# An attention and conditional-convolution kernel: a 3x3 layer in five steps of taps, shorter work ahead of the first scores, and new tables of places

## The diff under test

The nine taps are done in five steps instead of six: three vertical neighbours pair columns 0 and 1 (four steps read hpad: three pairs and the single tap in row 2, column 2), and the fifth step reads a new tile, hrow, made by two transfers from hpad, which pairs the taps of rows 0 and 1 in column 2. The host lays the weights out to match. The first scores wait for 8 row maxima of tiles instead of 13; 9 are done ahead and 4 more are put beside the usual ones at steps 1, 2, 3 and 7 of the first section. The first image is normalised and split in halves of 512 places. The last block's softmax sums are inverted by halves straight from PSUM, and the last projection follows half by half; the last tile of results goes into o instead of waiting for a y buffer. The batch-norm constants are computed later, and the tables of places are new.

```diff
-TAPS = 6
+TAPS = 5
-PLACES = {1: [("qk", 0, 6)], 2: [("proj", -1, 0)], 3: [("row", 0, 1)], 4: [("gna", 1, 0), ("proj", -1, 1)],
-          5: [("gnb", 1, 0), ("qk", 0, 7)], 8: [("proj", -1, 2)], 9: [("proj", -1, 3)], 10: [("router", -1, 0)], 11: [("row", 0, 2)],
-          12: [("qk", 1, 0)], 15: [("qk", 1, 1)], 16: [("qk", 1, 2)], 19: [("v", 1, 0), ("row", 0, 3), ("v", 1, 1), ("v", 1, 2)],
-          21: [("v", 1, 3)], 22: [("qk", 1, 3)], 24: [("v", 1, 4)], 25: [("v", 1, 5)], 26: [("v", 1, 6)], 27: [("row", 1, 0)],
-          28: [("v", 1, 7)], 29: [("qk", 1, 4)], 30: [("qk", 1, 5)]}
-HALVES = {2: [("z", 0, 0)], 4: [("z", 0, 1), ("conv1", -1, 0)], 5: [("conv2a", -1, 0), ("conv2", -1, 0), ("z", 0, 2)],
+PLACES = {0: [("qk", 0, 6)], 2: [("proj", -1, 0)], 3: [("row", 0, 1)], 4: [("gna", 1, 0)], 5: [("gnb", 1, 0)], 6: [("proj", -1, 1)],
+          7: [("qk", 0, 7)], 8: [("proj", -1, 2)], 9: [("proj", -1, 3)], 10: [("router", -1, 0)], 11: [("row", 0, 2)],
+          12: [("qk", 1, 0)], 15: [("qk", 1, 1)], 16: [("qk", 1, 2)], 17: [("v", 1, 0)], 18: [("v", 1, 1)],
+          19: [("row", 0, 3), ("v", 1, 2)], 21: [("v", 1, 3)], 22: [("qk", 1, 3)], 24: [("v", 1, 4)], 25: [("v", 1, 5)],
+          26: [("v", 1, 6)], 27: [("row", 1, 0)], 28: [("v", 1, 7)], 29: [("qk", 1, 4)], 31: [("qk", 1, 5)]}
+HALVES = {2: [("z", 0, 0)], 3: [("z", 0, 1)], 4: [("conv1", -1, 0)], 5: [("conv2a", -1, 0), ("conv2", -1, 0), ("z", 0, 2)],
...
 AHEAD = 5
-FIRST_PAIRS = 8 + AHEAD
+EXTRA = (1, 2, 3, 7)
+FIRST_PAIRS = 8 + AHEAD - len(EXTRA)
-WORK = {1: [("qk", 0, 6)], 2: [("proj", -1, 0)], 3: [("row", 0, 1), ("stats", 1, 0), ("stats", 1, 1), ("recip", -1, 3), ("gna", 1, 0)],
-        4: [("proj", -1, 1), ("gnb", 1, 0)], 7: [("qk", 0, 7)], 8: [("proj", -1, 2)], 9: [("proj", -1, 3)],
...
+WORK = {0: [("qk", 0, 6)], 2: [("proj", -1, 0)], 3: [("stats", 1, 0), ("row", 0, 1), ("stats", 1, 1), ("gna", 1, 0)],
+        5: [("gnb", 1, 0), ("recip", -1, 3)], 6: [("proj", -1, 1)], 7: [("qk", 0, 7)], 8: [("proj", -1, 2)], 9: [("proj", -1, 3)],
...
-LOADS = {2: [("v1", 0, 0)], 17: [("xin", 2, 0)], 21: [("xin", 2, 1), ("xin", 2, 2)], 29: [("xin", 2, 3)]}
+LOADS = {9: [("xin", 2, 0)], 14: [("xin", 2, 1), ("v1", 0, 0)], 17: [("xin", 2, 2)], 21: [("h", -1, 0)], 28: [("xin", 2, 3)]}
...
+            def copy_h(i):
+                sp.wait_ge(read["conv1"], i + 1)
+                sp.dma_start(hrow[own(0), :], hpad[own(0), 0:PAD]).then_inc(hrow_loaded, 16)
+                sp.dma_start(hrow[own(1), 0:PAD - PW], hpad[own(0), PW:PAD]).then_inc(hrow_loaded, 16)
...
+                    if kind == "conv2":
+                        pe.wait_ge(hrow_loaded, 32 * i + 32)
-                    for tap in (range(3) if kind == "conv2a" else range(3, 6)):
-                        dy, dx = tap % 3, 2 * (tap // 3)
+                    for tap in (range(4) if kind == "conv2a" else (4,)):
+                        dy, dx = ((0, 0), (1, 0), (2, 0), (2, 2), (0, 2))[tap]
+                        source = hpad if kind == "conv2a" else hrow
...
-            pe.wait_ge(max_read, 2 * FIRST_PAIRS)
+            job("row", 0, 0, [], S[:, 1, 0, :])
+            pe.wait_ge(max_read, 2 * 8)
             pe.wait_ge(consts_set, CONSTS_SET)
             scores(0, 0)
...
-            for c in range(CC):
-                normalise(0, c)
+            for hf in range(NH):
+                for c in range(CC):
+                    nc.scalar.activation(x_hi[:, c, px(hf)], xin[:, c, px(hf)], ACT.Identity, bias=gbi[:, c:c + 1], scale=gsc[:, c:c + 1])
+                    nc.scalar.activation(xin[:, c, px(hf)], xin[:, c, px(hf)], ACT.Identity, bias=gbi[:, c:c + 1],
+                                         scale=gsc[:, c:c + 1]).then_inc(xn_ready if hf else x0_ready, 1)
...
                     if f >= YBUF:
-                        wait(dve, y_stored[f - YBUF], 16 * i + 16)
+                        if not (isinstance(i, int) and i == B - 1):
+                            wait(dve, y_stored[f - YBUF], 16 * i + 16)
...
+            def normalise_last(n):
+                f, part = BLOCKS - 1, slice(HALF // 2 * n, HALF // 2 * n + HALF // 2)
...
+                nc.vector.reciprocal(rz[:, f % 2, part], MS[:, 0, part]).then_inc(rz_ready, 1)
```

More of the change, by code:

```diff
@@ L97 @@
[L97 to L105, removed]
@@ L108 @@
-LOADS = {2: [("v1", 0, 0)], 17: [("xin", 2, 0)], 21: [("xin", 2, 1), ("xin", 2, 2)], 29: [("xin", 2, 3)]}
+EXTRA = (1, 2, 3, 7)
+FIRST_PAIRS = 8 + AHEAD - len(EXTRA)
+WORK = {0: [("qk", 0, 6)], 2: [("proj", -1, 0)], 3: [("stats", 1, 0), ("row", 0, 1), ("stats", 1, 1), ("gna", 1, 0)],
+        5: [("gnb", 1, 0), ("recip", -1, 3)], 6: [("proj", -1, 1)], 7: [("qk", 0, 7)], 8: [("proj", -1, 2)], 9: [("proj", -1, 3)],
+        10: [("router", -1, 0), ("gates", -1, 0)], 11: [("row", 0, 2)], 14: [("qk", 1, 0)], 15: [("qk", 1, 1)], 16: [("qk", 1, 2)],
+        18: [("row", 0, 3)], 19: [("recip", 0, 0)], 22: [("qk", 1, 3), ("recip", 0, 1)],
+        27: [("row", 1, 0), ("recip", 0, 2), ("conv3", -1, 0), ("conv3", -1, 1)], 29: [("qk", 1, 4)],
+        31: [("qk", 1, 5), ("conv3", -1, 2), ("conv3", -1, 3)]}
@@ new lines @@
+ACT_WORK = {7: [("normal", 1, 0)], 9: [("normal", 1, 1)], 10: [("product", -1, 0), ("product", -1, 1)], 13: [("product", -1, 2)],
+            14: [("product", -1, 3)], 15: [("product", -1, 4)], 16: [("product", -1, 5)], 18: [("product", -1, 6), ("product", -1, 7)]}
+POOL_WORK = {5: [("deviations", 1, 0)], 6: [("affine", 1, 0)], 9: [("norm", -1, 3), ("split", 1, 0)],
+             11: [("gates", -1, 0), ("split", 1, 1), ("mix", -1, 1)], 14: [("mix", -1, 2)], 15: [("mix", -1, 3)], 16: [("mix", -1, 4)],
+             17: [("mix", -1, 5)], 18: [("mix", -1, 6), ("mix", -1, 7)], 23: [("norm", 0, 0)], 25: [("norm", 0, 1)], 31: [("norm", 0, 2)]}
@@ L168, in build @@
         hpad = sb("hpad", [P, PAD + 2])
+        hrow = sb("hrow", [P, PAD])
         h2 = sb("h2", [P, HALF])
@@ L202, in build @@
         norm_loaded = sem("norm_loaded")
+        gavg_loaded = sem("gavg_loaded")
+        x0_ready = sem("x0_ready")
+        x0_split = sem("x0_split")
         wqkv_loaded = sem("wqkv_loaded")
@@ L206, in build @@
         dve_set = sem("dve_set")
+        bn_set = sem("bn_set")
         w_hi_ready = sem("w_hi_ready")
@@ L213, in build @@
         v1_loaded = sem("v1_loaded")
+        hrow_loaded = sem("hrow_loaded")
         rows_loaded = sem("rows_loaded")
@@ L302, in all_jobs, with result @@
             return [j for n in range(STEPS) for j in PLACES.get(n, []) + (HALVES.get(n // BATCH, []) if n % BATCH == BATCH - 1 else [])]
+        def result(i, f):
+            return o[:, 0, px(0)] if isinstance(i, int) and (i, f) == (B - 1, 3) else y[:, f % YBUF, :]
         def borrows(kind, f):
@@ L315, in sections, with fills_at @@
             section(B - 1, False, True)
-        def fill_at(i, n, last):
-            b, m = divmod(n + 8 + AHEAD, 8)
-            return None if last and b >= BLOCKS else (i + b // BLOCKS, b % BLOCKS, m)
+        def fills_at(i, n, first, last):
+            t = FIRST_PAIRS + n + sum(p < n for p in EXTRA) if first else 8 + AHEAD + n
+            tiles = range(t, t + 1 + (first and n in EXTRA))
+            return [(i + t // 32, t % 32 // 8, t % 8) for t in tiles if not (last and t >= 32)]
         def own(a):
@@ L434, in section @@
                             load_v1(i + di)
+                        if kind == "h" and not first:
+                            copy_h(i + di)
                 if first:
@@ L449, in _ @@
                 sp.dma_start(ex[:, e, :], experts[:, e, :]).then_inc(ex_loaded[e], 16)
-            for f in range(6):
+            for f in range(4):
                 dup(0, f)
@@ L453, in _ @@
             rows(0, 0)
+            for f in range(4, 6):
+                dup(0, f)
             for f in range(4):
@@ L461, in _ @@
             section(B - 1, False, True, False)
+            copy_h(B - 1)
             for f in range(4):
@@ L543, in _ @@
                 pool.wait_ge(consts_set, count)
+            pool.wait_ge(bn_set, 1)
+            nc.gpsimd.tensor_tensor(bn_rs[:, :], bn_var[:, :], neghalf[:, :], ALU.pow).then_inc(bn_pow, 1)
             def section(i, first, last):
@@ L597, in job @@
                     p, isq, hf = f // 4, f % 4 // 2, f % 2
-                    if f == 0:
+                    if f == 0 and isinstance(i, int) and i == 0:
+                        pe.wait_ge(dve_set, 1)
+                        pe.wait_ge(x0_split, 2)
+                    elif f == 0:
                         pe.wait_ge(xsplit_ready, 2 * i + 2)
-                        if isinstance(i, int) and i == 0:
-                            pe.wait_ge(dve_set, 2)
+                    elif f == 1 and isinstance(i, int) and i == 0:
+                        pe.wait_ge(xsplit_ready, 2)
                     col = (0 if isq else C) + p * P
@@ L620, in job @@
                     hf, oc = f // CC, f % CC
-                    if oc == 0 and at_end and hf == 1:
-                        pe.wait_ge(o_last_norm, 1)
```

(125 more changed lines are left out.)

26 lines of the change are left out of this document (11 added, 15 removed).

## The program it belongs to

```python
# layer 0, for each image: attention over the 1024 places, 4 heads of 64 channels
xn   = group_norm(x, 32 groups)
q, k, v = split(qkv_w @ xn + qkv_b)
attn = softmax(q^T k / 8)                      # 1024 x 1024 for each head
x    = x + proj_w @ (v attn^T) + proj_b
# layer 1, for each image: convolutions with weights mixed from 8 experts
rw   = sigmoid(mean(x) @ router_w.T + router_b)
w1, w2, w3 = sums over the experts, weighted with rw
h    = relu(bn(conv1x1(x, w1)))                # 256 -> 64 channels
h    = relu(bn(conv3x3(h, w2, padding=1)))     # 64 -> 64 channels
out  = relu(bn(conv1x1(h, w3)) + x)            # 64 -> 256 channels
```

## The kernel as it stood

| | |
|---|---|
| median of 3 runs | 2053.33 us (2052.08 to 2059.14) |
| the profiled execution's own time | 2058.66 us |
| its span | 2056.9 us |
| mean granted TensorE clock | 0.989 |
| PE busy | 1891.7 us, 92% |
| POOL busy | 1453.5 us, 71% |
| ACT busy | 1089.9 us, 53% |
| DVE busy | 1042.4 us, 51% |

### Its profile

One profiled execution on the slowest core, in us unless ns is written; L12 is line 12 of the kernel. 1 busy time (PEld: TensorE's weight loads), 2 busy tenths in 40 slices (PEclk: granted clock), 3 DMA queues, 4 the chain that ended last, 5 costly groups with the idle time before them and its releaser, 6 DMA issues.

```text
span 2056.9 us, 28956 instructions
## 1 busy us (share of the span) xinstructions
PE 1891.7 (92%) x8388; PEld 1073.6 (52%) x8388; DVE 1042.4 (51%) x1812; ACT 1089.9 (53%) x1498; POOL 1453.5 (71%) x829
## 2 busy tenths in 40 slices
PE   4999999999999999999999999999999999999986
PEld 4555555555555555555555555555555555555542
DVE  5546455454544546455364554545455364554514
ACT  3545546555465555646455465564655546455452
POOL 3667768677686776857767587776868758677582
PEclk9999999999999999999999999999999999999998
DMA  3112322223232222322223222232322223222132
GB/s 90 46 49 62 108 83 73 82 62 92 86 88 76 59 86 82 97 77 74 80 61 107 77 77 82 62 92 87 87 82 56 83 82 97 77 68 70 57 103 82
DMA packets 94113, 161.58 MB, mean 79 GB/s; under 512 B 25600, under 2 KB 26368, under 8 KB 94080
## 3 DMA queue, kind: packets, MB, share of 16 engines
q1 hardware_dynamic: 94080, 161.17, 26.9%
HBM read 101.61 MB, written 17.04 MB: 58 GB/s over the span
## 4 chain that ended last, share of the span: by engine, by line
PE 78%; issue 7%; DVE 6%; ACT 5%; POOL 2%; DMA 1%; DVEq 0%; ACTq 0%; SPq 0%; POOLq 0%
PE PV L722 22%; PE SB L582 13%; PE MS L688 10%; PE S L706 9%; PE S L709 8%; PE SB L626 5%; PE SB L662 4%; DVE K L959 2%; POOL psum_p L556 2%; PE SB L671 1%; PE SB L649 1%; PE MS L616 1%; DVE mx L922 1%; ACT Q L810 1%; ACT hpad L840 1%
## 5 line engine op out<-in xcount | busy, mean ns | idle before, releaser
L556 POOL TENSOR_TENSOR psum_p<-psum_p,prob 128x1024 f32<-128x1024 f32 x384 | 914.2, 2381 | 197.5 <-ACT prob L795 178.6
L922 DVE TENSOR_REDUCE mx<-MS 128x1 f32<-128x512 f32 x998 | 641.8, 685 | 597.3 <-PE MS L688 589.3
L795 ACT ACTIVATE prob<-S 128x1024 f32<-128x1024 f32 x512 | 519.5, 1023 | 301.3 <-PE S L709 297.8
L722 PE MATMUL PV<-prob,V 128*64 128x512 f32 x2048 | 475.6, 607 | 0.0
L706 PE MATMUL S<-Q,K 128*128 128x512 f32 x1024 | 445.0, 435 | 13.0 <-ACT prob L795 10.0
L709 PE MATMUL S<-Q,K 128*128 128x512 f32 x1024 | 402.1, 393 | 0.0
L688 PE MATMUL MS<-K,Q 128*128 128x512 f32 x998 | 336.8, 405 | 34.1 <-ACT zrow L828 11.9
L722 PEld LDWEIGHTS PV<-prob,V 128*64 128x64 f32 x2048 | 137.4, 138 | 259.9 <-issue 229.7
L706 PEld LDWEIGHTS S<-Q,K 128*128 128x128 f32 x1024 | 192.5, 188 | 152.4 <-issue 86.8
L688 PEld LDWEIGHTS MS<-K,Q 128*128 128x128 f32 x998 | 184.8, 187 | 123.4 <-DVE mx L922 52.2
L513 POOL TENSOR_TENSOR mix<-mix,ex 128x768 f32<-128x768 f32 x90 | 165.0, 1833 | 74.7 <-ACT ex L856 72.8
(11 more groups left out here) (153 smaller groups left out, 1804.8 us busy)
## 6 DMA issues: line engine op xcount, KB each, us to landing
ex<-in_experts_dram SPq DMA_DIRECT2D x122, 384.0 KB, 3.5
xin<-in_x_dram SPq DMA_DIRECT2D x64, 256.0 KB, 3.0
K<-K SPq DMA_DIRECT2D x128, 128.0 KB, 2.3
Q<-Q SPq DMA_DIRECT2D x128, 128.0 KB, 2.2
x<-in_x_dram SPq DMA_DIRECT2D x64, 256.0 KB, 3.5
out_dram<-y SPq DMA_DIRECT2D x64, 256.0 KB, 2.1
rz<-z_dram SPq DMA_DIRECT2D x126, 128.0 KB, 2.9
V<-v_next SPq DMA_DIRECT2D x16, 512.0 KB, 2.9
```

The source lines that it names most:

```text
L556: nc.gpsimd.tensor_tensor(acc, first_in, prob[:, s % PBUF, :, :], ALU.add).then_inc(add_done, 1)
L722: last = nc.tensor.matmul(PV[own(a), :], V[:, b // NH, kt, a * D:a * D + D], prob[:, s % PBUF, a, :], start=(kt == 0), stop=(kt == KT - 1))
L795: nc.scalar.activation(prob[:, s % PBUF, :, :], S[:, s % 2, :, :], ACT.Exp, scale=D ** -0.5).then_inc(exp_done, 1)
L922: nc.vector.reduce_max(mx[:, b % 2, nh, m:m + 1], MS[:, nh, :], AX.X).then_inc(max_read, 1)
```

## On the chip

Faster: a run takes 3.1% less time than it did.

The kernel after takes 1990.26 us as the median of 4 runs (1988.35 to 1990.51), against 2053.66 us (4 runs, 2052.08 to 2059.14) of the kernel before beside it: a ratio of 0.9685, with a 95% interval from 0.9666 to 0.9704, or 63 us less. The forecast was 2020 us, 33 us less, with a range from 2003 to 2038 us; the time lies 13 us under it.

The account below looks back on a forecast made before the run. TensorE, busy for 92% of the span, was taken to bound the kernel; savings of 14, 17 and 8 us made 39 us, lowered to 33 us because the table part was least sure: 2020 us, range 2003 to 2038 us.

Parts of the forecast that it names:

- The convolution: Tap steps on TensorE: ten instead of twelve an image save 0.9 us an image, 14 us in all.
- The two transfers that copy the padded image: Copy for the new tap step: started some steps ahead of the last pair, it should be hidden.
- The two ends: Start and end of the kernel, where nothing overlaps: about 9 us less, counted as 8 us.
- 3 us by halves: First image's normalisation and split by halves, not whole tiles: the first product starts about 3 us earlier.
- 5 us by fewer maxima: Ahead of the first scores: four fewer row maxima at 1.23 us each save 5 us.
- 3 us given back in the first section: First section: matmuls moved into it give back 3 us of the 5 us saved on maxima.
- The 1.2 us that the last convolution was to give: End of the kernel: one sixth of a slow convolution goes, 1.2 us of 7.07 us.
- The tables: TensorE's waits for Q and V copies, 2.3 us an image: half counted as saved, 1.1 us an image, about 17 us.
- let half come back: TensorE waits removed mid-run: some return at another place, so only half, 1.1 us an image, was counted.
- Lowering the sum from 39 to 33 us: Whole kernel: the total saving was cut to 33 us because the table part was the least sure.
- The rival that SyncE's queue, stopped for the first layer's output, would hold back other transfers: SyncE queue holds back later Q, K or sum transfers; with delayed row maxima, 2062 us; chance of slower 0.04.
- the moved VectorE jobs would delay row maxima by 2.5 us an image: VectorE, same rival: moved jobs delay row maxima 2.5 us an image; with held-back transfers, 2062 us; chance of slower 0.04.

## Looking back

### Why the prediction was right in its direction and too small in its size

The time fell by 63 us where 33 us had been forecast. **The main cause of the gain is the new tables.** Put alone into the kernel before, they took 44 us off (2012.2 against 2056.4 us); taken alone out of the kernel after, they cost 47 us.

- **The convolution, forecast at 14 us from ten tap steps in place of twelve: right.** With six steps of taps put back the kernel took 2004.3 us, 14 us more than the 1990.3 us of the change, and an image 0.9 us more. The two transfers that copy the padded image were hidden, as forecast: no matmul waited for them.
- **The two ends, forecast at 8 us: right as a sum, at the start by luck.** Two kernels that differ only in them took 2012.2 and 2004.3 us, 7.9 us. At the start the forecast was 8 us less before the first scores, 3 us by halves and 5 us by fewer maxima, with 3 us given back in the first section. In these two kernels the first exponential starts 13.3 us earlier (42.4 against 55.7 us), but the first job of layer 1 only 4.9 us (226.5 against 231.4 us), so 8.4 us were given back: both terms were too small, and their difference came out right. Nor did the first product come earlier by halves alone: of its 5.1 us in the kernel after (16.7 against 21.8 us), 3.0 us were won before the normalisation started and 2.1 us in it. The end won 3.4 us. The 1.2 us that the last convolution was to give were 0.4 us (6.71 against 7.07 us): it had five sixths of the matmuls, but ran at a mean granted clock of 0.67 instead of 0.76.
- **The tables, forecast at 17 us: this step failed.** It took two waits of TensorE (for Q before a projection, and for the copies of V), 2.3 us an image, and let half come back. The half was about right and the base was not. With the tables alone in the kernel before, most of the waits for K between two jobs went too (5.1 to 1.4 us in four images) and those for the group sums (2.5 us to nothing): summed over TensorE's waits from 900 to 1400 us, 3.9 us an image were removed. Of this 1.8 us came back, as waits for Q before the first V job (3.9 us in four images) and for row maxima (3.1 to 6.5 us). That leaves 2.1 us; an image became 2.4 us shorter. The remaining 0.3 us is most likely the longer first matmuls after each wait (0.39 us where their neighbours show 0.28 us); this was argued from the rows and not isolated. Over 15 images 2.4 us are 36 us.
- **The clock, for which the sum had no term: the step that was missed.** In the kernel before, six images in the middle were 1.6 us longer than the rest. In each the granted clock fell to its lower level for about 3.4 us, right after a crowd of four short jobs at one step, in which TensorE waited 0.69, 0.46 and 0.53 us for one bank. Those six are 9 us; with the 36 us they come to 45 us, where 44 us were measured. Moving two of the four jobs one and two steps ahead, and nothing else, removed all six stretches and took 27 us off (2029.3 us).
- **Lowering the sum from 39 to 33 us** because the table part was the least sure moved the forecast the wrong way. The part that was least sure was also the one that had been counted from an incomplete list of waits.
- **The rival that SyncE's queue, stopped for the first layer's output, would hold back other transfers, and that the moved VectorE jobs would delay row maxima by 2.5 us an image:** the first half did not come. The time with the copies is 14 us under the time without, all that the saved tap steps are worth (0.86 us an image in the chain). The second came in small: the waits for row maxima grew by 0.9 us an image (3.1 to 6.5 us in four), though whether the moved VectorE jobs did it was not isolated.

In this case the clock fell after waits of 0.76, 0.69, 0.46 and 0.53 us within seven microseconds, none of them long. That agrees with the Trainium skill, "TensorE: Matmul & The Clock Gate", section "A second HAM failure mode: psum-queue depth-cycling", which tells of a kernel that cycles through PSUM banks, idles briefly between groups of matmuls and loses throughput as the clock goes to and fro; 1.6 us for each such image is what it cost here.

The strongest evidence for how the two costs work together came from putting the four jobs back on one step in the kernel after: 2095.6 us, 105 us more. In these tables two of ScalarE's expert products (an expert's weights times its gate) stand at the step before, each waiting about 1.1 us for a load, and the copy of V comes behind them. TensorE waited 3.35 us and then ran at half clock for seven to ten microseconds, once an image. With one product moved a step later as well, three runs took 2028 to 2037 us and two 2064 and 2068 us. So the product's place accounts for most of the 105 us, and some 40 us remain while the jobs are gathered. The Trainium skill, "Perfetto Trace Analysis", section "Tensor Engine Instruction (MATMUL, LD_WEIGHTS)", says of ScalarE that it is strictly first in, first out; the trace shows it, with the V matmuls done at 993.6 us and their copy started at 996.4 us, after the two products and an exponential.

What stays open: whether the clock falls in an image or not depends on more than the program, since the kernel with that product moved gave runs of 2028 us (mean granted clock 0.993) and of 2068 us (0.970). Nor does the same crowd bring it down in each image: in the kernel before it fell in two images in a row and then not in three, and in the kernel after with the tables of before in every third one. What decides it was not tried. The waits for K and for the group sums that the rest of the new tables removed were not taken apart either; an image took 122.9 us with the two V jobs moved alone and 121.9 us with all tables, against 124.3 us.

### What to carry to other kernels

Where many short jobs take turns in one bank, sum all the waits of the engine that bounds the kernel over a whole repeat, not only those that the change names; then ask which will move elsewhere (here nearly half did, 1.8 of 3.9 us), and measure the repeat time itself from a job that comes once in it. Look for places where several such waits stand close together: besides their own time they can cost clock (1.6 us each time here), and spreading two jobs over two neighbouring steps was worth 27 us here. A table of places is right only as a whole: the same four jobs on one step took the kernel from 1990 to 2096 us, for the most part because another engine's table had put work that waits for loads ahead of what they need.

### What the runs showed that was not expected

- TensorE's granted clock fell to 1.2 GHz behind four waits of 0.46 to 0.76 us that stood close together, in a kernel where it is 92% busy.
- A single wait of 3.35 us an image was followed by 7 to 10 us at half clock, and a kernel with it took 105 us more over the whole kernel, of which the waits themselves are about 50 us (13.9 us in four images over 15).
- The same program, the one with the four jobs gathered and the product moved, was measured at 2028 us and at 2068 us, with mean granted clocks of 0.993 and 0.970.
